# DLRM tower with compressed interactions: small tables loaded in two parts, a fifth product ahead of W2, mask copies moved

## The diff under test

Each small table's load becomes two: the first with the largest multiple of 16 partitions (112 of 125, or 96 of 100), the second with the rest (13 or 4). The waits count twice as many loads. TensorE makes five products with a table's rows, not four, before it waits for W2. On VectorE, the bias product and the mask copies come behind the copies of the turned fields instead of ahead of them.

```diff
--- before.py
+++ after.py
@@ -262,8 +262,13 @@
             return bass.AP(tensor=cols.tensor, offset=cols.offset, dep_tracking_offset=cols.dep_tracking_offset,
                            ap=[cols.ap[0], [step, n], cols.ap[1]])
 
-        def small_table(f):
-            return small[0:small_rows[f], SMALL.index(f), :], tables[f].rearrange("(v l) d -> v (l d)", l=LO)
+
+        LOADS = 2
+
+        def small_table(f, i):
+            cut = small_rows[f] // 16 * 16
+            rows = (slice(0, cut), slice(cut, small_rows[f]))[i]
+            return small[rows, SMALL.index(f), :], tables[f].rearrange("(v l) d -> v (l d)", l=LO)[rows]
 
 
         NF_LOADS = [DPT] + [min(DPT, ND - DPT * t) for t in range(NT0)]
@@ -286,13 +291,14 @@
             sp.dma_start(idx[:], ids.rearrange("(c p) f -> p c f", p=P)).then_inc(ld_idx, 16)
             sp.dma_start(w0_raw, w0).then_inc(ld_w0, 16)
             for f in SMALL[::2]:
-                sp.dma_start(*small_table(f)).then_inc(ld_small, 16)
+                for i in range(LOADS):
+                    sp.dma_start(*small_table(f, i)).then_inc(ld_small, 16)
             sp.dma_start(b1_rows[:], b1.unsqueeze(0).to_broadcast([P, H])).then_inc(ld_const, 16)
             sp.dma_start(mask[:], mask_in).then_inc(ld_const, 16)
             for i, b_ in enumerate((b0, b1, b2)):
                 sp.dma_start(bias[:, i:i + 1], b_.rearrange("(p o) -> p o", o=1)).then_inc(ld_const, 16)
 
-            sp.wait_ge(ld_small, 16 * len(SMALL))
+            sp.wait_ge(ld_small, 16 * LOADS * len(SMALL))
             sp.dma_start(w2_raw, w2).then_inc(ld_w2, 16)
             sp.dma_start(w1_raw, w1).then_inc(ld_w1, 16)
             for t in range(2):
@@ -471,8 +477,8 @@
             for g in range(HOT_TURNS, HOT_TURNS + W0_TURNS):
                 turn_weights(g)
 
-            pe.wait_ge(ld_small, 16 * len(SMALL))
-            ahead = len(small_ps) + 1
+            pe.wait_ge(ld_small, 16 * LOADS * len(SMALL))
+            ahead = len(small_ps) + 2
             for i in range(ahead):
                 pick_rows(i)
             pe.wait_ge(ld_w2, 16)
@@ -719,20 +725,20 @@
                         nc.vector.scalar_tensor_tensor(lane, src, x0_scalar(t, j), lane, ALU.mult,
                                                        ALU.add).then_inc(dve_done, 1)
 
+            def copy_rows(q, rows, made):
+
+                nc.vector.tensor_copy(x0_part(q, rows), part_bank(0, q)[0:ROWS_X0, :].rearrange(
+                    "j (d r) -> j d r", r=P)[:, :, rows]).then_inc(made, 1)
+
+            for q in (2, 3):
+                dve.wait_ge(emb_turned, q + 1)
+                copy_rows(q, slice(0, BS), x0_first)
+            copy_rows(2, slice(BS, P), x0_rest)
             dve.wait_ge(ld_const, 16 * 5)
             nc.vector.tensor_scalar(bias16[:], bias[:, 0:3:2], float(D), None, ALU.mult).then_inc(consts_made, 1)
             for q in range(2):
                 for g in range(TPS):
                     nc.vector.tensor_copy(x0_blk[:, q, g, NF, :], mask[:]).then_inc(consts_made, 1)
-            def copy_rows(q, rows, made):
-
-                nc.vector.tensor_copy(x0_part(q, rows), part_bank(0, q)[0:ROWS_X0, :].rearrange(
-                    "j (d r) -> j d r", r=P)[:, :, rows]).then_inc(made, 1)
-
-            for q in (2, 3):
-                dve.wait_ge(emb_turned, q + 1)
-                copy_rows(q, slice(0, BS), x0_first)
-            copy_rows(2, slice(BS, P), x0_rest)
             for t in range(NT0):
                 l0_products(0, t)
             x1_tails(0)
@@ -759,7 +765,8 @@
         def _(act):
             act.dma_start(ident[:], ident_in).then_inc(ld_ident, 16)
             for f in SMALL[1::2]:
-                act.dma_start(*small_table(f)).then_inc(ld_small, 16)
+                for i in range(LOADS):
+                    act.dma_start(*small_table(f, i)).then_inc(ld_small, 16)
 
             def copy_turned(g):
                 kind, a, b_ = turns[g]
```

More of the change, by code:

```diff
@@ L720, in y_bank @@
                                                        ALU.add).then_inc(dve_done, 1)
[L722 to L726, removed]
             def copy_rows(q, rows, made):
@@ L735, in _ @@
             copy_rows(2, slice(BS, P), x0_rest)
+            dve.wait_ge(ld_const, 16 * 5)
+            nc.vector.tensor_scalar(bias16[:], bias[:, 0:3:2], float(D), None, ALU.mult).then_inc(consts_made, 1)
+            for q in range(2):
+                for g in range(TPS):
+                    nc.vector.tensor_copy(x0_blk[:, q, g, NF, :], mask[:]).then_inc(consts_made, 1)
             for t in range(NT0):
```

## The computation

```python
e = jnp.stack([tbl_0[ids[:, 0]], tbl_1[ids[:, 1]], ..., tbl_38[ids[:, 38]]], axis=1)   # (512, 39, 16)
# three layers, H = 128; Wr = W.reshape(H, 39, fields of Xi)
Xi = e
for W, b in ((W0, b0), (W1, b1), (W2, b2)):
    Xi = einsum('hjk,bjd,bkd->bhd', Wr, X0, Xi) + b[None, :, None]    # X0 = e
    res.append(Xi.sum(axis=2))
z = concatenate(res, axis=1)
h = maximum(concatenate([z, dense_ctx], axis=1) @ W_top1 + b_top1, 0)
h = maximum(h @ W_top2 + b_top2, 0)
y = h @ W_top3                                                      # (512, 1)
```

## The kernel as it stood

| what | value |
|---|---|
| time, median of 3 runs | 710.04 us (709.27 to 710.15) |
| profiled execution: its own time / span | 708.59 us / 706.7 us |
| busy: TensorE, VectorE, GpSimd, ScalarE | 681.2, 577.3, 424.1, 350.1 us |
| granted TensorE clock over the span, mean | 0.995 |
| ScalarE's ten table issues (L762) | from 1.20 us, 7.41 us in all |
| TensorE idle before the first product with a table (L462) | 4.31 us, ended by a table's DMA |
| TensorE idle before W2's first turn (L379) | 2.98 us, ended by W2's DMA |

### Its profile

How to read it: one execution, slowest core, us unless ns; L and a number is a source line. 1 busy time by engine, 2 the same in 40 slices (tenths; PEclk the granted TensorE clock), 3 DMA queues, 4 the chain that set the end, 5 groups by cost and what they waited for, 6 DMA issues and landing times.

```text
span 706.7 us, 10397 instructions
## 1 busy us (share of the span) xinstructions
PE 681.2 (96%) x2773; PEld 499.6 (71%) x2773; DVE 577.3 (82%) x1976; ACT 350.1 (50%) x1055; POOL 424.1 (60%) x396
## 2 busy tenths in 40 slices
PE   3789999999999999999999999999999999999998
PEld 3756677777777776777777776777777777778583
DVE  6467999989999998989893598989999999999400
ACT  2164454565546464756361263755555555546303
POOL 6437878645888788458886278535445454545400
PEclk9999999999999999999999999999999999999999
DMA  5814330002331210013330120003330202000000
GB/s 144 296 29 104 102 103 17 3 1 71 107 103 44 62 50 4 1 32 104 102 88 4 29 80 5 0 2 100 101 96 19 85 21 79 1 0 1 0 1 0
DMA packets 29536, 38.73 MB, mean 55 GB/s; under 512 B 9774, under 2 KB 15043, under 8 KB 29222
## 3 DMA queue, kind: packets, MB, share of 16 engines
q1 hardware_dynamic: 23742, 36.14, 16.7%
q0 software_dynamic: 4352, 1.12, 2.1%
q10 hardware_dynamic: 1384, 0.82, 0.4%
HBM read 10.09 MB, written 0.00 MB: 14 GB/s over the span
## 4 chain that ended last, share of the span: by engine, by line
PE 83%; DVE 11%; DMA 3%; issue 1%; SPq 1%; ACT 1%; ACTq 0%
PE y_ps L431 18%; PE y_ps L433 18%; PE y_ps L432 17%; PE acc L413 14%; DVE prod L719 7%; PE z_ps L447 5%; PE g_ps L440 4%; PE y_ps L553 2%; DMA g_sum<-in_L_rec_W 1%; DMA rep<-in_tbl 1%; DVE x_tail L693 1%; DVE z L697 1%; SPq L289 1%; DVE w_tail L659 1%; PE y_ps L494 1%
## 5 line engine op out<-in xcount | busy, mean ns | idle before, releaser
L719 DVE SCALAR_TENSOR_TENSOR prod<-y_ps,x_p,prod 128x128 f32<-128x128 f32 x1600 | 435.8, 341 | 48.4 <-PE y_ps L433 46.2
L854 ACT ACTIVATE prod<-y_ps,x_p 128x128 f32<-128x128 f32 x768 | 219.6, 369 | 274.7 <-PE y_ps L433 272.6
L431 PE MATMUL y_ps<-w_head,x_head 128*128 128x512 f32 (+1 forms) x640 | 306.8, 479 | 4.2 <-DVE prod L719 4.1
L433 PE MATMUL y_ps<-w_head,x_tail 128*128 128x512 f32 (+1 forms) x640 | 249.6, 390 | 0.0
L432 PE MATMUL y_ps<-w_tail,x_head 128*128 128x512 f32 (+1 forms) x640 | 249.1, 389 | 0.0
L345 POOL TENSOR_TENSOR prod<-prod 128x896 f32<-128x896 f32 x64 | 135.7, 2120 | 172.2 <-DVE prod L719 171.5
L335 POOL DMA_INDIRECT emb<-in_tbl,idx x136 | 140.7, 1035 | 55.5 <-issue 29.8
L431 PEld LDWEIGHTS y_ps<-w_head,x_head 128*128 128x128 f32 x640 | 120.3, 188 | 60.3 <-DVE prod L719 20.1
L432 PEld LDWEIGHTS y_ps<-w_tail,x_head 128*128 128x128 f32 x640 | 120.6, 188 | 45.8 <-issue 23.6
L433 PEld LDWEIGHTS y_ps<-w_head,x_tail 128*128 128x128 f32 x640 | 120.2, 188 | 26.1
L413 PE MATMUL acc<-z_ring,w_tiles 117*128 117x512 f32 (+1 forms) x224 | 114.4, 594 | 1.5 <-DVE z_ring L681 1.5
(11 more groups left out here) (93 smaller groups left out, 290.7 us busy)
## 6 DMA issues: line engine op xcount, KB each, us to landing
rep<-x_sb SPq DMA_DIRECT2D x350, 78.0 KB
g_sum<-in_L_rec_W SPq DMA_DIRECT2D x2, 2496.0 KB, 12.4
emb<-in_tbl,idx POOLq DMA_INDIRECT x136, 2.7
rep<-in_W_top SPq DMA_DIRECT2D x1, 768.0 KB, 4.8
z_ring<-in_L_rec_W SPq DMA_DIRECT2D x1, 760.5 KB, 5.6
rep<-in_tbl ACTq DMA_DIRECT2D x7, 78.1 KB
rep<-in_W_top SPq DMA_DIRECT2D x1, 512.0 KB, 5.4
rep<-in_tbl SPq DMA_DIRECT2D x6, 78.1 KB
```

What stands on the lines that cost most here:

```text
L431: pe.matmul(dst, head, wh, start=True, stop=False)
L433: pe.matmul(dst, tail, wh, start=False, stop=True).then_inc(y_ready, 1)
L719: nc.vector.scalar_tensor_tensor(lane, src, x0_scalar(t, j), lane, ALU.mult, ALU.add).then_inc(dve_done, 1)
L854: nc.scalar.activation(prod[:, t % 2, i], y_ps[(t * BANKS + k) % SLOTS][:, m * H:(m + 1) * H], ACT.Copy, scale=x0_scalar(t, j)).then_inc(a ...
```

## Forecast, written ahead of the run

The prediction took the first 46 us, a serial chain from the last small table through W2's landing to its turns, as what the change acts on; 4.5 + 1.5 + 1.1 + 0.5 = 7.6 us gave 702.5 us, range 700.5 to 706.0.

## Measured

The kernel now needs 0.89% less time.

The changed kernel takes 703.75 us (median of 6 runs, 702.40 to 705.11), against 709.65 us before (6 runs, 708.70 to 713.42). The ratio is 0.9911, with a 95% interval of 0.9886 to 0.9936, so the kernel is faster by 0.9%. The profiled execution took 702.40 us, with a span of 700.6 us, against 708.59 and 706.7 us.

The account below looks back on a forecast made before the run.

Parts of the forecast that it names:

- Tables: Start: two-part loads spread evenly over the DMA engines, so W2 is sent for at 14.5 us, 4.5 us earlier.
- issuing for the new bound: SyncE at the start: twenty issues at 0.45 us end near 11 us, the five constants' issues near 14 us.
- The danger that the forecast named: SyncE's table loads: if issue cost fills 8.58 us, W2 starts near 23 us, kernel about 712 us; slower 0.04.
- W1 follows W2, and the rest shifts as a whole: Behind W2's load: W1 comes after W2, the gathers end in time, and everything later moves earlier together; no separate gain.
- the fifth product and the clock: TensorE around W2: the fifth product leaves the stretch behind W2, 1.5 us, and faster first turns gain 1.1 us.
- TensorE's idle time before W2 shrinks, so the first eight turns take 0.9 us: TensorE at W2's landing: less idling makes eight turns take 0.9 us, not 1.97, a gain of 1.1 us.
- Mask copies: VectorE before the first field products: the mask copies, 0.63 us, fall into a wait, a gain of 0.5 us.

## Afterwards

### Why the forecast of 702.5 us came close, and which of its steps missed

**The main cause.** The changed kernel takes 703.75 us instead of 709.65 because its first field products start at 40.17 us instead of 45.47, and most of that, 3.75 us, is W2 being sent for at 15.26 instead of 19.01 us. SyncE sends for W2 when the last small table has landed, and the tables land earlier because a first part of 112 or 96 partitions spreads evenly over the DMA engines: their share between 6 and 10 us rose from 0.57 to 1.27, the rate from 136 to 228 GB/s. With all else as in the changed kernel and the same number of loads, but cut at 115 and 10, or 50 and 50 partitions, the last table landed at 18.6 us and the kernel took 707.63 us, 3.9 us more, so it isn't the number or the size of the parts but where the cut lies. The Trainium skill, page DMA: Bandwidth & Descriptors, section "Why a DMA increments its semaphore by 16 and not by 1", says that a copy issued by SyncE or ScalarE runs on the largest number of engines up to 16 that divides its outer size: 5 for 125 or 115 partitions, 10 for 100 or 50, 16 for 112 and 96. The landings of both cuts agree with it, at 15.2 and 18.6 us; the traces don't show single engines.

**How the 6.1 us between the two profiled spans come about.** Tables landed 3.75 us earlier, less 0.08 for W2's own load. W2's first turn to the first copy of W1: 9.39 us before, 8.28 after, gain 1.11. The ten copies and tails of W1: 0.11 lost. From the last tail to the first field products: 1.24 us before, 0.61 after, gain 0.63. Sum 5.30. The loop gained 1.0 us more, and 78 products of the last stage took 18.79 us instead of 18.57 and gave 0.2 back.

**Tables: right in direction, 4.5 us forecast, 3.75 measured.** The forecast took issuing for the new bound and put it near 14 us. Issuing was cheaper, 7.98 us for twenty loads against 8.58 us for ten, since an issue no longer takes 0.9 us on average but 0.4; SyncE was through with the constants at 12.1 us and waited until 15.26. The landings still bound W2. The danger that the forecast named, twenty issues in 17 us and a kernel of 712 us, didn't come.

**The first step that missed: W1 follows W2, and the rest shifts as a whole.** The forecast gave the fifth product and the clock 2.6 us together, which needs W1 to be there when W2's turns end. Before, W1 landed at about 34.9 us (15.5 us after its issue at 19.38) and its first copy started at 37.78; since that copy follows the landing by 0.74 us in the changed kernel, 2.1 us of slack hid the landing, and no wait showed. With the fifth product alone moved ahead, the copy started at 35.51 us, already held by W1. Shortening the work behind W2 used up that slack: in the changed kernel TensorE waits 1.73 us for W1 at 32.3 us. With half of W1 left out of the load, the stretch from W2's first turn to W1's first copy took 7.09 us, a gain of 2.3 us on 9.39; with all of it 8.28 us, a gain of 1.1. So without W1's landing this term would have had nearly the forecast's size (2.3 of 2.6), though not for the forecast's reason (next paragraph), and the landing took 1.2 us of it back. W1 also took 16.6 us from issue to landing, against 15.5 before.

**The second step that missed: TensorE's idle time before W2 shrinks, so the first eight turns take 0.9 us.** The idle time didn't shrink: 3.01 us in the changed kernel, 2.98 before. The eight turns took 1.09 us instead of 1.97 all the same, because the half clock fell earlier, from 14 to 18 us, under work that W2's load hides. Where it falls isn't settled by the fifth product: in the kernel cut at 115 and 50, also with five products ahead, TensorE stood still for only 1.87 us and the same eight turns took 1.66 us. So that this term came out was in part luck; what sets the place of the low stretch stays open.

**Product and clock, apart.** With four products ahead and all else changed, the stretch from W2's first turn to W1's first copy took 9.47 us, 1.2 more. With TensorE then kept busy by transposes that nobody reads, it took 7.80 us with the product still in it, and the first eight turns 1.09 instead of 1.88 us. Without the product, and with half of W1, it took 7.09 us. Of the 2.4 us between 9.47 and 7.09, the clock is thus 1.7 and the product itself 0.7 us; the forecast had 1.1 for the clock, and 1.5 for the product, its size mostly at the half clock. With the two-part loads alone the clock cost more than before: granted at 0.50 between 24 and 28 us behind 3.62 us without work, the stretch grew to 10.6 us and ate 1.2 of the 3.5 us that the tables had gained.

**Mask copies: 0.5 forecast, 0.63 at their place, and 1.0 more in the loop.** The forecast didn't see the second part. From the first field products to TensorE's second product of the loop's next step it took 31.0 us in each of the three kernels traced with the mask copies ahead of the fields' copies, and 30.0 us in each of the five with them behind. Two of these kernels, both with the loads in two parts and four products ahead of W2, differ in the order of these copies alone: it was 1.24 and 31.0 us (from the last tail to the first field products, and from there on) with the masks ahead, and 0.61 and 30.0 us with them behind. So the order is the cause of both parts. In the three, VectorE's first product of that step begins about 0.1 us ahead of GpSimd's addition, takes 2.8 us, and TensorE waits 1.5 us. In the five, the first product takes 0.68 us ahead of the addition, the second begins 0.9 us into it and takes 1.7 us, and TensorE waits 0.7 us. The addition itself starts 26.7 us behind the first field products in the three and 27.3 us in the five. That fits the 0.6 us by which the copies moved: in the program the gathers ahead of the addition wait for the turned fields, not for the copies. The medians of the pair, 706.64 and 705.47 us, go the same way but spread too much to show it, so the 1.0 us is read from traces. The Trainium skill, page GPSIMD Engine Reference, section Specifications, says that GpSimd shares its SBUF interfaces with VectorE and contends with those of VectorE's instructions that have two SBUF inputs; this product has two, and 2.80 us against 0.68 agrees, as do the 1.72 us of the one that began in the middle of the addition.

**Why the total came close.** Tables 0.8 too high, product and clock 1.5 too high, W1's copies 0.1 not foreseen, masks 1.1 too low by an effect in the loop that wasn't foreseen either, and 0.2 lost in the last stage: 7.6 us forecast against 6.1 in the traces and 5.9 in the medians. The range of 700.5 to 706.0 us held because the errors partly cancelled.

### What to carry to other kernels

When a load in front of a chain moves up, look up the landing of the next load too, even where no wait shows: a slack of 2.1 us was enough to hide the next bound, and that landing took 1.2 of the 2.6 us forecast for the work in front of it. A backlog beside a DMA share near 0.5 is worth a look at the partitions of the loads: 112 and 13 move faster than 125, while 115 and 10 hardly do. Before a short wait of TensorE is priced, compare the same instructions on both sides of it: the clock behind it can cost more than the work moved into it (1.7 against 0.7 us here). But a shorter wait is no reason to count on the full clock behind it.

### What the runs showed of the hardware

- Twice as many loads hardly took longer to issue: on SyncE 7.98 us for twenty against 8.58 us for ten, as an issue took 0.31 to 0.44 us each instead of up to 2.3 us, and on ScalarE 8.40 against 7.41 us.
- Where the half clock falls differs between near-equal kernels. With nearly the same gap ahead of W2 (3.01 us in the changed kernel, 2.98 before), eight turns behind it took 1.09 and 1.97 us: in the changed kernel the clock had been low from 14 to 18 us instead (0.50), under the products that W2's load hides. With a gap of only 1.87 us, in the kernel cut at 115 and 50, they took 1.66 us. So part of the gain between W2 and W1 is where that low stretch happens to lie.
- Two engines that begin within 0.13 us of each other on SBUF operands made a VectorE product 4 times as long (2.80 against 0.68 us). After a shift of 0.6 us, set 27 us earlier, that product ran clear of the other engine and the next one, which began 0.95 us into GpSimd's addition, took 1.72 us.
